# Seven of eight blocks of the down product by seven products of quarters

## What was changed

The down product of blocks 0 to 6 is made by seven products of quarters too. Per block, P (1024 rows x 1024 inner) and WD (1024 inner x 2048) are cut in two along each side; there are eight rounds n (half h of the columns by four row tiles), each of seven products d1 to d7 of four matmuls. VectorE makes the sums of P (SP1, SP2, SP4, and one in place), 16 operations a block in fp16, and adds six banks a round to X2. GpSimd makes the sums of the signs (WT1, WT2, WT4, and one in place), 32 operations of 128 x 512 a block. ScalarE copies two banks a round. The first product of the next set, p1, stands behind d1 of round 0. The signs of the first column half for the next block are made in rounds 4 to 7, those of the other half during the sets, and the signs of a set's gate or up weights in rounds 0 to 3. P is fp16, scaled by 2^-15; silu writes into P, and the up value is multiplied in place. Block 7 goes as before. The scratch for software DMA is 2048 bytes, and the SBUF base moves down with it.

```diff
@@ -79,21 +81,37 @@
...
 
+def down_of_set(i):
+
+    b, s = (i + 2) // NB, (i + 2) % NB
+    if b:
+        return [(NB * b + DOWN_ORDER[s], 1)]
+    if i < 2:
+        return [(DOWN_ORDER[4 + 2 * i + k], 0) for k in range(2)]
+    return [(DOWN_ORDER[2 * i - 4 + k], 1) for k in range(2)]
...
@@ -129,7 +147,7 @@
 
 
 def build_nc():
-    nc = bass.Bass("TRN2", target_bir_lowering=False)
+    nc = bass.Bass("TRN2", target_bir_lowering=False, dynamic_dma_scratch_size=2048)
 
     xt = nc.dram_tensor("xt", [NC_, 128, TW], F32, kind="ExternalInput").ap()
     xn = nc.dram_tensor("xn", [T, D], F32, kind="ExternalInput").ap()
@@ -235,11 +261,8 @@
...
-        P = at("P", [128, NB * T], BF16, r3 + 24576)
+        P = at("P", [128, NB * T], F16, r3 + 24576)
         WD = at("WD", [128, NB * D], F8, r3 + 40960)
-        GF = [at(f"GF{i}", [128, 512], F16, r3 + 40960 + 2048 * (NB - 2) + 1024 * i)
-              for i in range(4)]
-
...
@@ -248,8 +271,14 @@
...
+        SP1 = at("SP1", [128, 4 * 512], F16, r3 + 65536)
...
+        r5 = r4 + 16384
+        WT1, WT2, WT4 = (at(f"WT_{n}", [128, 4 * HALF], F8, r5 + 4096 * i)
+                         for i, n in enumerate((1, 2, 4)))
+        SP4 = [at(f"SP4{j}", [128, 512], F16, (r3 + 63488, r5 + 12288)[j // 2] + 1024 * (j % 2))
+               for j in range(4)]
...
@@ -273,6 +302,23 @@
...
+        def wd_part(j, o):
...
+        def wt_part(wt, j, h):
+            return wt[:, 1024 * j + 512 * h:1024 * j + 512 * h + 512]
+
+        BX, BR, BY, BZ = 4, 1, (2, 3), 0
+
+        DX, DR, DY, DZ = 5, (6, 7), (2, 3), (1, 0)
...
@@ -405,11 +456,51 @@
                 gpsimd.tensor_sub(S4[i % 2][:], parts_of(i)[1][:], S2[i % 2][:],
                                   saturate=False).then_inc(v_s4, 1)
 
-            for i in range(NW):
+            def down_sums(b, j, h):
+
+                n = NB * b + 4 * h + j
+                low, high = NB * b + j, NB * b + j + 4
+                b11, b12 = wd_part(j, 2 * h), wd_part(j, 2 * h + 1)
+                b21, b22 = wd_part(j + 4, 2 * h), wd_part(j + 4, 2 * h + 1)
+                t1, t2, t4 = (wt_part(m, j, h) for m in (WT1, WT2, WT4))
+                gpsimd.wait_ge(s_free, emptied(L_WD[low, h]))
+                if b >= 1:
+                    gpsimd.wait_ge(pe_d3, NB * (b - 1) + 4 * h + 4)
+                gpsimd.tensor_sub(t1, b12, b11, saturate=False).then_inc(g_wt1, 1)
+                gpsimd.wait_ge(s_free, emptied(L_WD[high, h]))
+                gpsimd.wait_ge(g_wt1, n + 1)
+                gpsimd.tensor_sub(b12, b22, b12, saturate=False).then_inc(g_wt3, 1)
+                gpsimd.tensor_sub(t2, b22, t1, saturate=False).then_inc(g_wt2, 1)
+                gpsimd.wait_ge(g_wt2, n + 1)
+                gpsimd.tensor_sub(t4, b21, t2, saturate=False).then_inc(g_wt4, 1)
+
+            def sums(i):
                 s3(i)
                 s1(i)
                 s2(i)
                 s4(i)
+
+            sums(0)
+            sums(1)
+            down_sums(0, 0, 0)
+            sums(2)
+            down_sums(0, 1, 0)
+            sums(3)
+            down_sums(0, 2, 0)
+            sums(4)
+            down_sums(0, 3, 0)
+            sums(5)
+            sums(6)
+            for j in range(4):
+                down_sums(0, j, 1)
+            for i in range(7, NW):
+                sums(i)
+                b, s = i // NB, i % NB
+                if s == 7 and b + 1 < NH // NB - 1:
+                    for j in range(4):
+                        down_sums(b + 1, j, 0)
+                if 1 <= b < NH // NB - 1 and s in (2, 4, 5, 6):
+                    down_sums(b, (2, 4, 5, 6).index(s), 1)
 
 
         def tensor_program(tensor):
@@ -603,31 +690,133 @@
                                      WD[:, k * D + 512 * o:k * D + 512 * o + 512],
                                      start=(k == 0), stop=(k == NB - 1))
 
+            def down_product(into, first, rows, cols):
+                for j in (0, 1, 3, 2):
+                    mm = tensor.matmul(bank(into), rows(j), cols(j),
+                                       start=(first and j == 0), stop=(j == 2),
+                                       skip_group_check=True)
+                return mm
+
+            def p_rows(low, half, n):
+                at = 512 * half + 128 * (n % 4)
+                return lambda j: P[:, (j + low) * T + at:(j + low) * T + at + 128]
+
+            def sum_rows(sp, n):
+                at = 128 * (n % 4)
+                return lambda j: sp[:, 512 * j + at:512 * j + at + 128]
+
+            def d1(b, n):
+                g, h = NB * b + n, n // 4
+                if n % 4 == 0:
+                    tensor.wait_ge(s_free, emptied(L_WD[NB * b + 3, h]))
+                if g >= 1:
+                    tensor.wait_ge(v_d11, g)
+                down_product(DX, True, p_rows(0, 0, n),
+                             lambda j: wd_part(j, 2 * h)).then_inc(pe_d1, 1)
+
+            def d2(b, n):
+                g, h = NB * b + n, n // 4
+                if n % 4 == 0:
+                    tensor.wait_ge(s_free, emptied(L_WD[NB * b + 7, h]))
+                if n == 0:
+                    tensor.wait_ge(v_p21, 4 * b + 3)
+                tensor.wait_ge(s_dy, g + 1)
+                down_product(DX, False, p_rows(4, 0, n),
+                             lambda j: wd_part(j + 4, 2 * h)).then_inc(pe_d2, 1)
+
+            def d7(b, n):
+                g, h = NB * b + n, n // 4
+                if n == 0:
+                    tensor.wait_ge(v_ps3, 4 * b + 4)
+                if n % 4 == 0:
+                    tensor.wait_ge(g_wt3, NB * b + 4 * h + 4)
+                if g >= 2:
+                    tensor.wait_ge(v_d21r, g - 1)
+                    tensor.wait_ge(v_d22r, g - 1)
+                down_product(DR[n % 2], True, p_rows(0, 1, n),
+                             lambda j: wd_part(j, 2 * h + 1)).then_inc(pe_d7, 1)
+
+            def d6(b, n):
+                g, h = NB * b + n, n // 4
+                if n == 0:
+                    tensor.wait_ge(v_ps2, 4 * b + 4)
+                if n % 4 == 0:
+                    tensor.wait_ge(g_wt2, NB * b + 4 * h + 4)
+                tensor.wait_ge(s_dy, g + 1)
+                down_product(DY[n % 2], False, sum_rows(SP2, n),
+                             lambda j: wt_part(WT2, j, h)).then_inc(pe_d6, 1)
+
+            def d5(b, n):
+                g, h = NB * b + n, n // 4
+                if n == 0:
+                    tensor.wait_ge(v_ps1, 4 * b + 4)
+                tensor.wait_ge(s_dz, g + 1)
+                down_product(DZ[n % 2], False, sum_rows(SP1, n),
+                             lambda j: wt_part(WT1, j, h)).then_inc(pe_d5, 1)
+
+            def d4(b, n):
+                h = n // 4
+                if n % 4 == 0:
+                    tensor.wait_ge(g_wt4, NB * b + 4 * h + 4)
+                down_product(DY[n % 2], False, p_rows(4, 1, n),
+                             lambda j: wt_part(WT4, j, h)).then_inc(pe_d4, 1)
+
+            def d3(b, n):
+                g, h = NB * b + n, n // 4
+                if n == 0:
+                    tensor.wait_ge(v_ps4, 4 * b + 4)
+                tensor.wait_ge(v_d22, g + 1)
+                at = 128 * (n % 4)
+                down_product(DZ[n % 2], False, lambda j: SP4[j][:, at:at + 128],
+                             lambda j: wd_part(j + 4, 2 * h + 1)).then_inc(pe_d3, 1)
+
             p2(0)
             p6(0)
             p7(0)
             for i in range(NW):
+                apart = ends_block(i)
                 if i >= 1:
                     p6(i)
                     p2(i)
                 if i + 1 < NW:
                     p7(i + 1)
                 p5(i)
-                if i + 1 < NW:
+                if i + 1 < NW and not apart:
                     p1(i + 1)
                 p4(i)
                 p3(i)
-                if not ends_block(i):
+                if not apart:
                     continue
                 b = (i + 2) // NB
-                tensor.wait_ge(s_free, emptied(L_WD[i + 2, 1]))
+                if b < LAST:
+                    d1(b, 0)
+                    p1(i + 1)
+                    d2(b, 0)
+                    d7(b, 0)
+                    for n in range(NB):
+                        d6(b, n)
+                        if n >= 1:
+                            d2(b, n)
+                        if n + 1 < NB:
+                            d7(b, n + 1)
+                        d5(b, n)
+                        if n + 1 < NB:
+                            d1(b, n + 1)
+                        d4(b, n)
+                        d3(b, n)
+                    continue
+                for h in range(2):
+                    tensor.wait_ge(s_free, emptied(L_WD[NH - 1, h]))
 
                 tensor.wait_ge(v_p21, (i + 1) // 2)
                 for m in range(32):
                     if m == 16:
                         tensor.wait_ge(v_c12, i + 1)
-                    if 32 * b + m >= 3:
-                        tensor.wait_ge(v_acc, 32 * b + m - 2)
```

(281 more changed lines are left out.)

22 lines of the change are left out of this document (12 added, 10 removed).

## The computation

```python
xq = activation_quant(rms_norm(x))
g = silu(matmul(xq, sign(W_g).T))
u = matmul(xq, sign(W_u).T)
p = g * u
return matmul(p, sign(W_d).T)      # D = 2048, H = 8192; 1024 rows per core
```

## Baseline

| what | us |
|---|---|
| all timed executions | 2064.65, 1742.11 |
| median | 1903.38 |
| the profiled execution's own time | 1742.17 |
| its span (slowest core; the others 1738.8 and more) | 1740.6 |
| TensorE matmuls busy | 1706.5 (98%) |
| VectorE busy | 744.5 (43%) |
| ScalarE busy | 758.1 (44%) |
| GpSimd busy | 518.1 (30%) |

### Profiler output for the unedited kernel

How to read it: one execution, slowest core, us unless ns; L and a number is a source line. 1 busy time by engine, 2 the same in 40 slices (tenths; PEclk the granted TensorE clock), 3 DMA queues, 4 the chain that set the end, 5 groups by cost and what they waited for, 6 DMA issues and landing times.

```text
span 1740.6 us, 24580 instructions; the slowest of 8 cores (1738.8 to 1740.6 us)
## 1 busy us (share of the span) xinstructions
PE 1706.5 (98%) x8316; PEld 792.2 (46%) x8368; DVE 744.5 (43%) x1028; ACT 758.1 (44%) x906; POOL 518.1 (30%) x268
## 2 busy tenths in 40 slices
PE   5999999999999999999999999999999999999998
PEld 2444444444454444444444444444444444444443
DVE  2444344436875343344334333433433343343367
ACT  1443333331447714740761474076147407614733
POOL 2000000000007622650661265066126506612610
PEclk9999999999999999999999999999999999999999
DMA  9755555541348824860882486088249608824824
GB/s 296 238 194 194 194 190 181 178 155 49 121 136 237 257 73 121 262 198 2 255 252 73 128 261 192 3 254 252 73 130 260 192 3 259 246 73 128 263 70 169
DMA packets 80186, 296.36 MB, mean 170 GB/s; under 512 B 9152, under 2 KB 9280, under 8 KB 79168
## 3 DMA queue, kind: packets, MB, share of 16 engines
q1 hardware_dynamic: 77760, 285.35, 54.4%
q0 software_dynamic: 2304, 9.44, 1.7%
HBM read 286.37 MB, written 8.39 MB: 169 GB/s over the span
## 4 chain that ended last, share of the span: by engine, by line
PE 96%; DMA 2%; POOL 0%; DVE 0%; issue 0%; ACT 0%; ACTq 0%; DVEq 0%; POOLq 0%
PE PS L523 43%; PE PS L601 25%; PE PS L464 6%; PE PS L421 6%; PE PS L419 6%; PE PS L427 3%; PE PS L425 3%; DMA XS<-xt 2%; PE PS L592 2%; PE PS L417 2%; POOL XS L380 0%; PE PS L475 0%; DVE X L864 0%; PE PS L482 0%; DVE ST L871 0%
## 5 line engine op out<-in xcount | busy, mean ns | idle before, releaser
L601 PE MATMUL PS<-WD,P 128*128 128x512 fp8e4 x2048 | 443.3, 379 | 0.9
L601 PEld LDWEIGHTS PS<-WD,P 128*128 128x128 bf16 x2048 | 199.8, 98 | 244.4 <-issue 4.6
L941 ACT ACTIVATE A<-STG 128x1024 fp8e4<-128x1024 f32 x252 | 263.1, 1052 | 68.8 <-DMA STG<-fu 41.7
L864 DVE SCALAR_TENSOR_TENSOR X<-PS,RS,X 128x512 f32<-128x512 f32 x256 | 192.1, 750 | 224.8 <-PE PS L601 224.3
L386 POOL TENSOR_TENSOR S<-A,A 128x1024 fp8e4<-128x1024 fp8e4 x61 | 126.9, 2080 | 503.4 <-ACT A L941 503.4
L523 PE MATMUL PS<-XQ,S 128*128 128x512 f16 x992 | 234.3, 379 | 0.8 <-ACT R L1018 0.8
L523 PE MATMUL PS<-XQ,A 128*128 128x512 f16 x976 | 230.6, 379 | 0.0
L523 PE MATMUL PS<-BT,A 128*128 128x512 f16 x976 | 230.4, 379 | 0.0
L1012 ACT COPY PS<-PS 128x512 f32<-128x512 f32 x62 | 35.4, 571 | 419.0 <-PE PS L523 418.9
L421 PE MATMUL PS<-XB,WT 128*128 128x512 bf16 x512 | 196.0, 383 | 1.6
L419 PE MATMUL PS<-XB,WT 128*128 128x512 bf16 x481 | 184.6, 384 | 0.0
(11 more groups left out here) (102 smaller groups left out, 1509.8 us busy)
## 6 DMA issues: line engine op xcount, KB each, us to landing
STG<-fg SPq DMA_DIRECT2D x128, 512.0 KB, 5.8
STG<-fu SPq DMA_DIRECT2D x128, 512.0 KB, 5.9
STG<-fd SPq DMA_DIRECT2D x128, 512.0 KB, 5.9
STG<-wo SPq DMA_DIRECT2D x32, 512.0 KB, 7.7
STG<-wf SPq DMA_DIRECT2D x30, 512.0 KB, 6.9
STG<-wi SPq DMA_DIRECT2D x30, 512.0 KB, 6.3
STG<-wg SPq DMA_DIRECT2D x30, 512.0 KB, 8.4
XS<-xt POOLq DMA_DIRECT2D x16, 576.0 KB, 25.0
```

What stands on the lines that cost most here:

```text
L601: return tensor.matmul(bank(5 + m % 3), P[:, k * T + 128 * t:k * T + 128 * t + 128], WD[:, k * D + 512 * o:k * D + 512 * o + 512], start=( ...
L864: vector.scalar_tensor_tensor(x2_part(t, o), bank(5 + m % 3), RS[:, t:t + 1], x2_part(t, o), ALU.mult, ALU.add).then_inc(v_acc, 1)
L941: scalar.activation(dst, STG[load % SLOTS][:], AF.Sign, saturate=False).then_inc(s_free, 1)
```

## Expected

The prediction took TensorE to bound the kernel where the change acts. From 1742.1 us it took 48.0 for removed matmuls and added 7 (block ends), 3 (GpSimd) and 1 (DMA scratch): 1705 us, range 1694 to 1728.

## Measured

Run time went up by 1.1%.

| | us |
|---|---|
| before, median of 8 | 1742.74 |
| after, median of 9 | 1762.07 |
| ratio | 1.0111, 95% interval 1.0099 to 1.0124 |

What follows compares the result with a forecast made beforehand.

Steps and rivals of the forecast that it cites:

- 32 matmuls fewer in each of seven blocks, 48.0 us removed: Down product on TensorE, blocks 0 to 6: 256 matmuls become 224 at 0.214 us each, 48.0 us removed, all on the path.
- VectorE fits, with 36 us of additions in a stage of 48 us: Down stage: VectorE's 48 additions per block instead of 32, 0.75 us each, fit beside TensorE, off the path.
- Four row sums behind the last set, at most 1 us lost per block: Before the first summed product, 12 to 16 matmuls hide one gate product and four row sums; 7 us allowed in all.
- GpSimd hides its 32 operations of half width, 3 us allowed: Behind some sets, GpSimd's added operations at 1.0 us each take 4.3 us; idle time and slack hide most, 3 us allowed.
- A smaller DMA scratch, 1 us: Sixteen input loads: the smaller scratch may slow their descriptors; 1 us allowed, with a tail.
- The way to the other side: Sets with sums: half-width GpSimd operations cost as much as full ones, 10 us lost in six blocks, about 1765 us.

## Afterwards

### Why the prediction missed: fp16 row sums that meet GpSimd

It forecast 1705 us, 2% faster, and the kernel became 1.1% slower, 1762.07 us. The main cause: VectorE's sums of fp16 rows have both sources in SBUF, and such an operation stands still while GpSimd runs one. In company they took 1.48 us on average, up to 2.2, against 0.42 us alone; the eight that stand before the last set of a block took 11.8 us, and TensorE waited 5.3 us for the addition behind them and came back at half its clock. With GpSimd made to wait twice per block until VectorE has made its sums, and nothing else changed, the kernel took 1716.9 us, 45 us less.

- *32 matmuls fewer in each of seven blocks, 48.0 us removed.* This step holds. 224 fewer matmuls (8092 in the trace, 8316 before) of 0.216 us are 48.4 us. With most of the meetings taken away a block went from 152.2 to 147.6 us, 4.6 of the 6.9 us that 32 matmuls are.
- *VectorE fits, with 36 us of additions in a stage of 48 us.* True of the additions: they have a source in PSUM, took 0.75 us with GpSimd or without, and a round of 28 matmuls took 6.04 to 6.05 us, which is 28 times 0.216. One wait of 0.6 us a block came with them.
- *Four row sums behind the last set, at most 1 us lost per block.* This is the step that failed: the prediction let TensorE's matmuls hide one product and four row sums at the end of a block. Only these were looked at. The eight ahead of the last set were given no term at all, though they stand in VectorE's queue ahead of an addition that p3, the last product of the set, needs, and all sixteen were costed as if VectorE were alone. The loss is 8.3 us a block, not 1: 5.3 of wait, 1.9 at the lower clock, 0.6 of a wait for an addition of a down piece, 0.5 not assigned. The diff shows both facts: two operands in SBUF, and a place where GpSimd works (its set sums run right across the sets).
- *The warning was in the profile before.* The product of gate and up value, also with two SBUF sources, averages 0.89 us in one group of two and 0.68 where the second source is in PSUM; one of that pair took 1.08 us while a GpSimd operation ran beside it. Over the whole run before, the slowest of its kind took 2.5 us. The groups of one stretch (732 to 780 us) of the kernel before:

```profile
L851 DVE TENSOR_TENSOR P<-GT,TG 128x512 bf16<-128x512 f16 x2 | 1.8, 888 | 0.2
...
L854 DVE TENSOR_TENSOR P<-GT,PS 128x512 bf16<-128x512 f16 x2 | 1.4, 682 | 0.2 <-PE PS L523 0.2
```

- *GpSimd hides its 32 operations of half width, 3 us allowed.* They were estimated at 1.0 us each, 4.3 us for a group of four. They took 1.1 us alone and 1.17 on average, and a group 4.6 to 5.5 us. In blocks 1 to 6 TensorE never waited for GpSimd; in block 0, where such a group follows each of four sets, it waited 4.9 us, so this term was 2 us small.
- *A smaller DMA scratch, 1 us.* TensorE's first feed-forward matmul began between 0.9 us earlier and 2.0 us later than before on the eight cores, 0.4 us later on average. An effect of this size can't be told from scatter.
- *The way to the other side.* The prediction named 1765 us, close to what came, but by another mechanism: half-width GpSimd operations that cost as much as full ones. They did not (1.1 against 2.0 us), so the closeness is luck.
- *The clock* had no term. Of the 8.3 us about 1.9 were paid after the wait, at 1.2 GHz. With all sixteen row sums moved behind the last set (1751.2 us), or with GpSimd held back only for the eight early ones (1751.6 us), the pauses were 3.3 and up to 4.1 us, and the clock fell behind most of them too (0.987 to 0.990 over the run); with GpSimd held back, and the pause down to 0.9 to 1.3 us, it did not (0.997 to 0.999).

The Trainium skill, in "SBUF — State Buffer", section "Who interferes with whom", says that a VectorE instruction with two SBUF inputs contends with a GpSimd instruction that reads SBUF, that the port pair which the two share is an exclusive lock, and that a VectorE instruction with at most one SBUF input, outside the 2-port modes, doesn't contend. These traces agree: 2.2 us beside 2.0 us operations, 1.3 beside 1.1, and 0.69 and 0.75 unchanged with a source in PSUM.

The kernel with GpSimd held back is still slower than its matmuls alone allow. Timed beside it, the kernel before took 1743.8 us; less 48.4 that is 1695.4 us, 21.5 below 1716.9. From the first down product to the last it takes 1030.4 us, and the kernel before, less 48.4, 1013.8: 16.6 us, about 2.4 in each of the seven stages. The rest falls before the first down product, which begins 2 to 6 us later than in the kernel before; on the slowest core 5.2 us of waits for GpSimd stand there.

### What to carry to other kernels

Give VectorE's operations two prices: one if a source is in PSUM, and one if both are in SBUF and GpSimd is at work, which in these runs was about the length of the GpSimd operation beside it. Work moved to GpSimd "because it is idle" can be paid for on VectorE, so lay the two engines' SBUF work side by side in time; a wait that holds the engine with slack (here GpSimd) can be worth more than the work it delays. When a burst is put into an in-order queue, price what stands behind it.

### What the runs showed of the hardware

- The hold is by operation, not by rate: a row sum that started with GpSimd's next operation, behind its pause of 0.2 us, got through in 0.41 us, and the row sum after it stood for 2.2 us again.
- It goes both ways, less strongly on GpSimd's side: GpSimd's operation of 2.01 us took up to 2.29 us beside row sums.
- The length of TensorE's pause alone does not tell what the clock costs behind it. After 5.28 us of idle time it ran twelve matmuls in 4.46 us; after one of 4.13 us sixteen in 6.34 us. Over all eight cores, with all row sums moved behind the set, 10 of the 48 pauses of 3.3 us in blocks 1 to 6 were followed by no matmul at 1.2 GHz, the others by 5 to 13 of them among the next 24; the 48 pauses of 5.3 us in the changed kernel by 7 to 9 (a matmul counts when 0.40 to 0.46 us pass until the next one starts).
